# One reordered step in the token-mixer stage of an adaLN block: statistics before h2, scatters one step later, the scaled l3 after the roots

**Profiler page.** How to read it: one execution, slowest core, us unless ns; L and a number is a source line. 1 busy time by engine, 2 the same in 40 slices (tenths; PEclk the granted TensorE clock), 3 DMA queues, 4 the chain that set the end, 5 groups by cost and what they waited for, 6 DMA issues and landing times.

```text
span 643.3 us, 11062 instructions
## 1 busy us (share of the span) xinstructions
PE 530.3 (82%) x2948; PEld 390.0 (61%) x2948; DVE 439.6 (68%) x1044; ACT 374.2 (58%) x898; POOL 296.3 (46%) x332
## 2 busy tenths in 40 slices
PE   6789999989389777777778765089999999999990
PEld 4444544547278566665566653068888888888870
DVE  3778878612347888789888886246777777777771
ACT  6467787741245444554445532068788788788770
POOL 7345555410023767777667776401324324324324
PEclk9799999989759999999999998579999999999995
DMA  6668767629751556556665462335545646546531
GB/s 196 195 201 277 237 209 225 219 75 299 270 170 38 135 192 179 143 165 156 195 177 143 127 130 88 130 117 181 188 140 195 192 138 200 190 133 200 176 115 33
DMA packets 92032, 108.80 MB, mean 169 GB/s; under 512 B 6256, under 2 KB 75264, under 8 KB 91872
## 3 DMA queue, kind: packets, MB, share of 16 engines
q1 hardware_dynamic: 81056, 84.52, 44.5%
q0 software_dynamic: 6272, 17.08, 7.4%
q10 hardware_dynamic: 4672, 6.82, 3.1%
HBM read 64.74 MB, written 25.76 MB: 141 GB/s over the span
## 4 chain that ended last, share of the span: by engine, by line
PE 50%; DVE 13%; POOL 13%; issue 10%; DMA 6%; ACT 5%; SPq 1%; POOLq 0%; DVEq 0%; ACTq 0%
PE bank L1204 15%; PE bank L1304 14%; PE bank L1137 11%; POOL roots L1068 5%; PE bank L1127 5%; ACT cent L629 3%; DMA convolved<-stage 2%; DVE marks L895 2%; PE bank L1162 2%; POOL sorted_rows L1076 2%; DVE cent L877 2%; DVE rows L879 2%; DVE zT_lo L848 1%; PE bank L1192 1%; POOL roots L1061 1%
## 5 line engine op out<-in xcount | busy, mean ns | idle before, releaser
L1094 POOL DMA_INDIRECT out<-o_rows,dst x68 | 72.1, 1061 | 153.0 <-DVE dst L975 136.7
L952 DVE TENSOR_TENSOR hid_lo<-hid,hid_hi 128x512 fp32r<-128x512 f32 x136 | 92.9, 690 | 58.4 <-ACT hid_hi L663 34.7
L1137 PE MATMUL bank<-hT,win_taps 128*128 128x512 f32 (+2 forms) x192 | 88.7, 599 | 0.0
L1076 POOL DMA_INDIRECT sorted_rows<-rows,pos x64 | 69.8, 1091 | 22.8 <-issue 22.2
L618 ACT ACTIVATE mlp<-bank 112x512 f32<-112x512 f32 x48 | 28.7, 598 | 83.7 <-PE bank L1204 83.7
L1137 PEld LDWEIGHTS bank<-hT,win_taps 128*128 128x128 f32 x192 | 35.9, 194 | 39.5 <-issue 36.7
L1204 PE MATMUL bank<-h2T_hi,pick_up 128*128 128x512 f32 x136 | 56.2, 413 | 0.0
L1204 PE MATMUL bank<-zT_hi,w_hi 128*112 128x512 f32 x96 | 41.0, 427 | 18.2 <-issue 14.8
L1304 PE MATMUL bank<-hid_hi,pick_down 128*128 128x512 f32 x136 | 53.6, 396 | 0.6 <-DVE hid_lo L952 0.6
L1221 PE MATMUL bank<-l3g,mlp 112*128 112x128 f32 x384 | 49.3, 279 | 0.6 <-DVE mlp L855 0.5
L1221 PEld LDWEIGHTS bank<-l3g,mlp 112*128 112x128 f32 x384 | 45.2, 191 | 3.1 <-DVE mlp L855 1.5
(11 more groups left out here) (170 smaller groups left out, 1338.4 us busy)
## 6 DMA issues: line engine op xcount, KB each, us to landing
pick_up<-w_both SPq DMA_DIRECT2D x17, 514.0 KB, 3.0
rows<-sorted_rows SPq DMA_DIRECT2D x17, 514.0 KB, 3.8
pick_down<-w_both SPq DMA_DIRECT2D x17, 514.0 KB, 3.1
toep_middle<-filter SPq DMA_DIRECT2D x8, 1024.0 KB, 7.2
toep_front<-filter SPq DMA_DIRECT2D x6, 1024.0 KB, 6.9
rows<-sorted_rows SPq DMA_DIRECT2D x17, 256.0 KB, 3.2
gate_rows<-stage ACTq DMA_DIRECT2D x16, 256.0 KB, 4.2
convolved<-stage SPq DMA_DIRECT2D x16, 256.0 KB, 4.6
```

Source lines behind the costliest of these rows:

```text
L952: dve.tensor_tensor(ring(hid_lo, k), ring(hid, k), ring(hid_hi, k).bitcast(F32), ALU.subtract).then_inc(S["hid_lo_s"], 1)
L1076: pool.indirect_dma_start(sorted_dram.ap(), bass.IndirectOffsetOnAxis(ap=pos[q % 2][:, j:j + 1], axis=0), rows[q][:, j * ROW:(j + 1) * ROW ...
L1094: pool.indirect_dma_start(out, bass.IndirectOffsetOnAxis(ap=dst[parity][:, j:j + 1], axis=0), o_rows[parity][:, j * P:(j + 1) * P], None). ...
L1137: i = pe.matmul(by_sequence(dst[:, :])[:, :, lag:], win_taps[:, at:at + P], by_sequence(h[:, :])[:, :, 0:length - lag], start=lag == 0, st ...
```

**Old kernel.**

| | before |
|---|---|
| time, median of 3 runs | 643.59 us |
| time of the profiled execution | 645.15 us |
| its span | 643.3 us |
| busy over the span: PE, DVE, ACT, POOL | 82%, 68%, 58%, 46% |
| busy of 20 us in the mixer (260 to 280 us): PE, DVE, ACT, POOL | 14.08, 17.34, 10.23, 14.91 us |
| granted TensorE clock there | 1.00 of full speed |
| last scatter of the mixer issued at | 410.99 us |

**Computes.**

```python
y   = (yconv + xv * D_skip) * x2            # yx in the kernel
y   = y @ out_proj_w.T + u                  # y2, kept in res
zm  = rmsnorm(y, post_norm_w)               # znorm, zT
mlp = gelu(zm @ l1_w.T) * (zm @ l2_w.T) @ l3_w.T     # FF = 336
x   = x + ga * (y + mlp)                    # x1; ga multiplies y (xg) and l3 (l3g)
h   = layernorm(x) * (1 + cb) + sb          # cent, then h2
gate = h @ gate_w.T                         # score; its sign picks one of 2 experts
x   = x + gb * (expert(h) + shared(h))      # the stage behind
```

**Modification.** Nothing is computed otherwise; the instructions of a step come in another order, and two of them in another step.

- DVE (VectorE): zT_lo, then both halves of x1 with their statistics (group s-3), then the first product of the gated part, and only then h2 and the score of group s-4; behind them y2 of group s, the second product, marks and back, the third product, and xg. Before, h2 and the score came second, x1's halves were apart, and y2 stood behind the places.
- ACT (ScalarE): znorm comes between the first and the second gelu; before, behind the third gelu and cent.
- POOL: the scatter of a group goes out a step later (group s-5 in step s), behind l3g; l3g (l3 times ga) is that of group s-2, made in the step that uses it, behind the roots; before it was that of group s-1, at the end of the step ahead.
- PE: znorm's transposes and the counting matmuls come behind the last of the gate and value matmuls and the input's first part, ahead of both halves of l3.
- The drain has five steps in place of four.

```diff
@@ mixer
-            for s in range(NG, NG + 4):
+            for s in range(NG, NG + 5):
                 step(s, s % 4)
@@ ACT
                     gelu(0)
+                if has(s, 1, loop):
+                    wait(act, "trZ", s - 1)
+                    hold(act, "roots_s", s)
+                    for j in range(TILES):
+                        i = act.activation(znorm[:, j * P:(j + 1) * P], tok(s - 1, j), ACT.Copy, scale=rms2[:, j:j + 1])
+                    i.then_inc(S["znorm_s"], 1)
                 if has(s, 2, loop):
                     gelu(1)
                     gelu(2)
...
                 if has(s, 1, loop):
-                    wait(act, "trZ", s - 1)
...
-                    i.then_inc(S["znorm_s"], 1)
                     act.wait_ge(S["trZ"], s)
@@ DVE, behind yx; the same blocks are taken out further down
+                if has(s, 2, loop):
+                    dve.wait_ge(S["zT_hi"], s - 1)
+                    low_part(zT, bank[1], "zT_lo")
+                if has(s, 3, loop):
+                    if has(s, 7, loop):
+                        dve.wait_ge(sorted_out[1 - q % 2], loaded_all(s - 7, 1 - q % 2))
+                    dve.wait_ge(S["gay_s"], s - 2)
+                    x1_half(0)
+                    x1_half(1).then_inc(S["bn2"], 1)
...
+                    dve.tensor_tensor(negm[:, :], mv[:, :].rearrange("p (j k) -> p j k", k=2)[:, :, 0], minus[:, :], ALU.mult).then_inc(S["mvar2"], 1)
+                if has(s, 2, loop):
+                    gated(0)
                 if has(s, 4, loop):
                     h2 = row_part(rows[q], ROW, 0, P)
...
                     dve.reduce_sum(score[:, :], p3, axis=mybir.AxisListType.X).then_inc(S["score_s"], 1)
...
+                if has(s, 0, loop):
+                    dve.wait_ge(S["outp"], s + 1)
+                    dve.tensor_tensor(group(s), bank[2][:, :], group(s), ALU.add).then_inc(S["y2_s"], 1)
+                if has(s, 2, loop):
+                    gated(1)
                 if has(s, 4, loop):
                     e = marks[:, TILES:2 * TILES]
...
+                if has(s, 2, loop):
+                    gated(2)
                     dve.wait_ge(ga_in[q % 2], loaded(s - 2, q % 2, 16))
@@ POOL
-                if has(s, 4, loop):
-                    pool.wait_ge(gb_in[q], s * 8 - 8 * q)
-                    hold(pool, "pos_s", s - 3)
...
-                if has(s, 1, loop):
-                    pool.wait_ge(ga_in[1 - q % 2], loaded(s - 1, 1 - q % 2, 16))
-                    wait(pool, "l3_mm", (s - 1) * SEQ)
+                if has(s, 2, loop):
+                    pool.wait_ge(ga_in[q % 2], loaded(s - 2, q % 2, 16))
+                    wait(pool, "l3_mm", (s - 2) * SEQ)
                     for b in range(SEQ):
...
                     i.then_inc(S["l3g_s"], 1)
+                if has(s, 5, loop):
+                    place = (q - 5) % 4
+                    pool.wait_ge(gb_in[place], s * 8 - 8 - 8 * place)
+                    hold(pool, "pos_s", s - 4)
+                    for j in range(TILES):
+                        pool.indirect_dma_start(sorted_dram.ap(), bass.IndirectOffsetOnAxis(ap=pos[1 - q % 2][:, j:j + 1], axis=0),
+                                                rows[place][:, j * ROW:(j + 1) * ROW], None).then_inc(sorted_out[1 - q % 2], 16)
@@ PE, behind gate_and_value(0, 2)
+                if has(s, 0, loop):
+                    pe.wait_ge(S["yx_s"], s + 1)
...
+                if has(s, 2, loop):
+                    gate_and_value(2, LB)
...
+                    inputs_first(1)
+                if has(s, 1, loop):
+                    pe.wait_ge(S["znorm_s"], s)
+                    wait(pe, "zT_lo", s - 1)
+                    transposes(bank[1], znorm).then_inc(S["trZ"], 1)
                 if has(s, 4, loop):
                     pe.wait_ge(S["marks_s"], s - 3)
...
                     i.then_inc(S["pre_s"], 1)
...
+                if has(s, 2, loop):
                     pe.wait_ge(S["l3g_s"], s - 1)
                     pe.wait_ge(S["mlp_s"], (s - 1) * FFC)
                     project_back(0)
...
                     project_back(1)
```

More of the change, by code:

```diff
@@ L632, in step @@
                 if has(s, 1, loop):
-                    wait(act, "trZ", s - 1)
-                    hold(act, "roots_s", s)
-                    for j in range(TILES):
-                        i = act.activation(znorm[:, j * P:(j + 1) * P], tok(s - 1, j), ACT.Copy, scale=rms2[:, j:j + 1])
-                    i.then_inc(S["znorm_s"], 1)
                     act.wait_ge(S["trZ"], s)
@@ L871, in step @@
                     dve.tensor_tensor(yx[:, :], y_now[q % 2][:, :], x2_now[q % 2][:, :], ALU.mult).then_inc(S["yx_s"], 1)
+                if has(s, 2, loop):
[7 more added lines that the diff above has]
+                    x1_half(1).then_inc(S["bn2"], 1)
+                    hold(dve, "bn2", s - 2)
+                    for j in range(TILES):
+                        i = dve.bn_aggr(mv[:, 2 * j:2 * j + 2], stats[:, 6 * j:6 * j + 6])
+                    i.then_inc(S["mean_s"], 1)
+                    dve.wait_ge(S["mean_s"], s - 2)
+                    dve.tensor_tensor(negm[:, :], mv[:, :].rearrange("p (j k) -> p j k", k=2)[:, :, 0], minus[:, :], ALU.mult).then_inc(S["mvar2"], 1)
+                if has(s, 2, loop):
+                    gated(0)
                 if has(s, 4, loop):
@@ L883, in step @@
                     dve.reduce_sum(score[:, :], p3, axis=mybir.AxisListType.X).then_inc(S["score_s"], 1)
[L884 to L888, removed]
+                if has(s, 0, loop):
+                    dve.wait_ge(S["outp"], s + 1)
+                    dve.tensor_tensor(group(s), bank[2][:, :], group(s), ALU.add).then_inc(S["y2_s"], 1)
                 if has(s, 2, loop):
-                    dve.wait_ge(S["zT_hi"], s - 1)
-                    low_part(zT, bank[1], "zT_lo")
+                    gated(1)
                 if has(s, 4, loop):
@@ L898, in step @@
                     dve.scalar_tensor_tensor(row_part(rows[q], ROW, ID, ID + 1)[:, :, 0], e, float(FAR), C("token")[:, ds((s - 4) * TILES, TILES)], ALU.mult, ALU.add)
[L899 to L906, removed]
                 if has(s, 2, loop):
-                    gated(0)
+                    gated(2)
                     dve.wait_ge(ga_in[q % 2], loaded(s - 2, q % 2, 16))
@@ L919, in step @@
                     dve.tensor_tensor(base[1 - q % 2][:, :], bank[3][:, TILES:TILES + 1], base[q % 2][:, :], ALU.add).then_inc(S["base_s"], 1)
[L920 to L925, removed]
                 if isinstance(s, int) and s == 1:
@@ L1071, in step @@
                     pool.tensor_tensor(nmr[:, :], negm[:, :], rstd2, ALU.mult).then_inc(S["nmr_s"], 1)
-                if has(s, 4, loop):
-                    pool.wait_ge(gb_in[q], s * 8 - 8 * q)
-                    hold(pool, "pos_s", s - 3)
-                    for j in range(TILES):
-                        pool.indirect_dma_start(sorted_dram.ap(), bass.IndirectOffsetOnAxis(ap=pos[q % 2][:, j:j + 1], axis=0),
-                                                rows[q][:, j * ROW:(j + 1) * ROW], None).then_inc(sorted_out[q % 2], 16)
-                if has(s, 1, loop):
-                    pool.wait_ge(ga_in[1 - q % 2], loaded(s - 1, 1 - q % 2, 16))
-                    wait(pool, "l3_mm", (s - 1) * SEQ)
+                if has(s, 2, loop):
+                    pool.wait_ge(ga_in[q % 2], loaded(s - 2, q % 2, 16))
+                    wait(pool, "l3_mm", (s - 2) * SEQ)
                     for b in range(SEQ):
-                        ga = mod_tile(ga_rows[1 - q % 2], 0, 1, b)[0:FW, :]
+                        ga = mod_tile(ga_rows[q % 2], 0, 1, b)[0:FW, :]
                         i = pool.tensor_tensor(l3g[:, b * FFC * P:(b + 1) * FFC * P].rearrange("p (n c) -> p n c", c=P),
@@ L1234, in step @@
                     gate_and_value(0, 2)
[L1235 to L1243, removed]
                 if has(s, 0, loop):
@@ L1258, in step @@
                     inputs_first(1)
-                    pe.wait_ge(S["l3g_s"], s - 1)
-                    pe.wait_ge(S["mlp_s"], (s - 1) * FFC)
-                    project_back(0)
                 if has(s, 1, loop):
@@ L1265, in step @@
                     transposes(bank[1], znorm).then_inc(S["trZ"], 1)
+                if has(s, 4, loop):
+                    pe.wait_ge(S["marks_s"], s - 3)
+                    wait(pe, "pos_s", s - 4)
+                    wait(pe, "base_s", s - 4)
+                    counts = bank[3][:, 0:TILES + 1]
+                    pe.matmul(counts, upper[:, :], marks[:, TILES:2 * TILES + 1], start=True, stop=False)
+                    for back_by in range(1, TILES + 1):
+                        i = pe.matmul(counts, ones[:, :], marks[:, TILES - back_by:2 * TILES - back_by + 1], start=False, stop=back_by == TILES)
+                    i.then_inc(S["pre_s"], 1)
                 if has(s, 2, loop):
+                    pe.wait_ge(S["l3g_s"], s - 1)
```

(2 more changed lines are left out.)

**Effect.** Run time stayed within half a per cent, up by 0.33%.

The changed kernel takes 645.93 us, the median of 20 runs (641.36 to 649.03); before it is 643.71 us, also of 20 (642.05 to 645.28). The ratio is 1.0033, with a 95% interval of 1.0020 to 1.0046: 0.3% slower. So the traces show what moved inside the kernel, and their spans alone do not show the difference.

A forecast was written before the change was run, and what follows sets the result against it. A loop through engines, no single engine, sets the mixer's step: 13.3 to 12.6 us (10.4 plus 2.2) saves 9 us over some 13 steps; the longer end costs 5.0 us; net about 4 us less, 639.5 us, range 630 to 649.

The forecast's parts named there:

- even chances of a clear gain: Whole kernel: faster by over 0.5% was given 0.50, within 0.5% 0.22, slower by over 0.5% 0.28.
- The new loop: Mixer step: with cent and h2 out of the loop through engines, a step falls from 13.3 to an estimated 12.6 us.
- everything between them: Mixer loop: 2.2 us added to 10.4 us for hand-overs, small DVE work and the pow held up by h2.
- the pow: Mixer loop: the roots on POOL, put at 2.4 us of the new step.
- 0.7 us saved in each of 13 steps: Mixer: a step falls from 13.3 to 12.6 us, so 9 us go over some 13 steps.
- The longer end: End of the mixer: four more scatters stand behind the last roots, costing 5.0 us, and the experts wait for them.
- The strongest counter-case: Mixer: h2 and pow/l3g delay each other, roots 0.7 us later, step stays 13.3 us, 648.6 us; no separate chance given.
- the term of 3.0 us for two halves of l3: Mixer loop: TensorE's two halves of l3 take 3.0 us of the new step's 10.4 us before additions.

**Why the time stayed where it was.**

The prediction was 639.5 us, 4 us less than before, with even chances of a clear gain; measured are 645.9 us, 2.2 us more.

**The main cause is TensorE's clock.** In the new order TensorE waits four times ahead of the l3 block: for y2, for znorm, for marks and for the last gated product, 2.1 us idle in 4.5. Behind these waits the clock was granted at 0.5 (1.2 in place of 2.4 GHz), and l3's 24 matmuls took 4.1 to 4.6 us in place of 2.9, in 11 of 15 steps: 17.4 us. l3 is on the loop that sets the step, since the next group's x1 and its statistics wait for it, so the loss was paid in full. With the waits filled by unread matmuls and nothing else changed, the clock stayed at 1.00, l3 took 2.9 us in every step, and the kernel took 629.4 us, 16.5 us less than the changed kernel and 2.1% less than before. Step by step, only the 11 steps with a slow l3 got shorter, ten of them by 1.5 to 1.6 us. Unread matmuls bring nothing by themselves: in the kernel before, in the longest wait of TensorE and at a clock of 1.00, 16 a step gave 646.2 us.

What in the new order takes the clock is only half known. That the idle time ahead of l3 has a part in it is shown by the run that filled it. That idle time alone, or waits that stand close together, take the clock is not: before the change TensorE was idle longer (3.0 us of a step of 13.3, against 2.1 of 12.2), and it had stretches of 4.5 us that were as empty, at a clock of 1.00 (busy time and count of each engine, granted clock, DMA share, GB/s):

```profile
289.60:294.10 4.50, 2.32 (x15) 1.41 (x14) 4.17 (x10) 1.30 (x7) 3.17 (x5) 1.00 0.80 211
```

```profile
232.90:237.40 4.50, 2.00 (x16) 1.81 (x16) 3.77 (x8) 3.49 (x15) 3.57 (x5) 1.00 0.34 111
```

Nor is it shown why one step of the changed kernel kept the clock and the next, with the same waits, lost it. The Trainium skill, "TensorE: Matmul & The Clock Gate", section "A second HAM failure mode: psum-queue depth-cycling", tells of another kernel in which TensorE idles briefly but often between groups of matmuls and its clock goes back and forth between the two levels. The trace of the changed kernel agrees, with 2.94 us and 4.57 us for the same block in two steps that follow each other; that of before, with waits as frequent and the clock at 1.00, does not.

**The new loop: mechanism right, gain too small.** The prediction took cent and h2 out of the loop and had a step fall from 13.3 to 12.6 us. Where the clock held, such a step lasted 12.24 us, and its pieces are those foreseen. In the kernel with the waits filled, from one second half of x1 to the next (279.65 to 291.89 us): 1.73 us to the first gated product (forecast 1.7), 2.05 us pow (2.4), 1.90 us to the second gated product, with znorm and a gelu (1.9), 1.38 us for two gated products (1.4), 2.94 us l3 (3.0), and 2.24 us for everything between them (2.2). So the one term of this sum that was off is the pow, taken from rows in which it lasted 2.35 us. The larger miss is in what was made of the sum: 0.7 us saved in each of 13 steps. From the first pow that takes the roots of two groups to the last pow there are 15 steps: 196.6 us before, 194.7 after, 177.6 with the waits filled. That is 1.27 us a step, and 19 us for the order with the clock kept, not the 9 forecast; the clock took back 17.

**The longer end: right.** With the scatters a step later, 12 of them in place of 8 stand behind the last roots. Forecast were 5.0 us, and the traces show 5.5 (from 11.4 to 16.9 us). It is not a fault of the change as a whole: with the scatters alone put back to their old step the end was 3.8 us shorter, but POOL then waited for the places and issued its scatters up to the next roots, and the kernel took 654.4 us, 8.5 us more. About 6 us of what it lost ahead of the last pow can be more slow l3 blocks (an estimate, from 13 slow blocks in place of 11); the rest is still more than the end gave back.

**The strongest counter-case, that h2 and the pow hold each other up: right in kind and in size, wrong in what follows.** It had the roots come 0.7 us later and the step stay at 13.3 us. From VectorE's negm to the end of the pow it is 3.04 us before (281.62 to 284.66 us) and 3.75 us in the kernel with the waits filled (281.17 to 284.92 us), so 0.7 us; but the step fell to 12.24 us with that in it. The small scale of the variance on GpSimd took 1.0 us on average in place of 0.5, and l3g's collision with marks went away (marks took 0.15 us on average in place of 1.68). With the waits filled and y2 moved ahead of h2 the scale fell to 0.19 us and the pow to 1.67, and the time only from 629.4 to 628.5 us. The Trainium skill, "SBUF — State Buffer", section "SBUF: two separate sides", says that a VectorE instruction with two SBUF inputs and a GpSimd instruction that reads SBUF exclude each other for a whole instruction. The traces agree for the scale (1.20 us, up to the end of the first h2 product, though it began 0.5 us ahead of it) and for marks before (2.05 us, up to the end of l3g). For the pow they do not: with y2 moved, the pow at 280.79 us took 1.67 us with a product of two SBUF operands (281.50 us, 0.68 us) wholly inside it, and neither was longer than elsewhere.

**The step that failed** is the term of 3.0 us for two halves of l3. It was taken from a trace in which the clock was 1.00, and carried into an order in which TensorE waits elsewhere; that the clock could fall was put at nothing, without a reason, neither in the sum nor among the counter-cases. Measured were 4.1 to 4.6 us in 11 of 15 steps, 17.4 us in all. That 639.5 us lies within 1% of the measured time is luck: the forecast gave the order 10 us too little and the clock nothing, where it took 17 us, and the two errors offset in part. With the clock kept the kernel took 14 us less than before, not 4.

Why the medians differ by 2.2 us and the profiled spans do not: in the profiled execution of before the mixer began 2.3 us later than in that of after. From the first pow to the last the mixer got 3.5 us shorter, the end 5.5 us longer, and what follows 0.2 us longer, which makes the 2.2 us. The changed kernel scatters over 7.7 us from run to run, before over 3.2 us. The granted clock over a whole run goes with it in part: in 8 of the 20 runs it was 0.916, with a median of 645.4 us; in the other 12 it was 0.906 to 0.913, with a median of 647.1 us. That fits a number of slow l3 blocks that differs from run to run, but only one execution of it has a trace.

**What to carry to other kernels.**

When a reordering moves where TensorE waits, check the granted clock of the stretch behind the new waits before taking durations over from the old trace. Here an l3 block on the loop that sets the step took 4.6 us in place of 2.9 behind four short waits. A few unread matmuls in those waits tell in one run whether the clock is the cause. They are not free everywhere: in the kernel before, whose clock was 1.00 without them, 16 a step made it 3.0 us slower. And a part of a change that lengthens the end of a stage by 5 us may still be what keeps its steps short; undo it alone before calling it the culprit.

**What was not expected of the hardware.**

- The clock fell behind 4.5 us in which TensorE was busy 2.37 us, with no single wait above 1.0 us. Over the same 180 us it was granted 0.91 on average, against 1.00 before, although the waits were no longer in sum; with 3.85 us busy of those 4.5 it stayed at 1.00. Yet before the change it also stayed at 1.00 with 2.00 us busy of 4.5, so this busy time alone does not tell when it falls.
- GpSimd's scale of 4 values took 0.19 us alone and 1.20 us while VectorE's product of two SBUF operands ran beside it, though by the profile it had begun 0.5 us ahead of the product; a VectorE product of 512 columns took 1.54 us in place of 0.69 beside l3g.
- Sixteen unread matmuls per step at a clock of 1.00 made the kernel before 3.0 us slower, with only the mixer's first two steps longer in the trace, by 1.4 us together.
